# Seven edits at the seams of a four-layer kernel: weights on separate semaphores, an extra maximum behind the last power, turns ahead of products, the context in quarters

## The chip, the cores and the metric

The kernel runs on one core of one Trainium2 chip, in one launch. The metric is the device time in microseconds, the median over the runs. The core's engines each work through their own program: TensorE multiplies matrices, ScalarE and VectorE do the elementwise work and read TensorE's results in PSUM, GpSimd does a few operations here, and SP issues nearly all DMAs. The engines are held together by semaphores.

## The reference, cut to what matters

Eight sequences of 56 tokens of width 256 pass through four layers. Each layer adds an attention and then a feed-forward part to the tokens, each behind a layer norm. Float32 throughout.

```python
x, ctx_2048 = ...                     # (8, 56, 256), (8, 1500, 256)
# layer 0: attention over a window of the context, then a lookup feed-forward
h = x_norm @ W1.T                     # 256 -> 1024
h = gelu(round(h / 0.1) * 0.1)
x = x + h @ W2.T
# layer 1: attention over the context as memory; then 16 experts and a shared one
# layer 2: linear attention with feature maps, keys and values from the context
q = (x_norm @ Wq.T + bq) ; q_feat = feature_map(q @ Wqf.T)
x = x + (q_feat @ sum_kv / ...) @ Wo.T + bo
# then a feed-forward part on values rounded to fp8
scale = max(abs(x_norm)) / (448 * 6)  # over all tokens and columns
qx = fp8(x_norm / scale / scale_of_row); h = silu(gate) * up   # 256 -> 704
scale2 = max(abs(h)) / (448 * 6)      # over everything again
x = x + fp8(h / ...) @ fp8(w_down).T
# layer 3: full attention, 16 heads of 128, over 1500 context keys
p = softmax((x_norm @ Wq) @ (ctx @ Wk).T); x = x + (p @ (ctx @ Wv)) @ Wo
# then 8 experts and a shared one, top 2
```

## The kernel before

**Tokens.** Each sequence's 56 tokens stand padded in 64, two sequences to a tile, so the tokens are four tiles (PAIRS) of 128 rows by 256, in two halves a of two tiles. A stage's products mostly run over 448 or 512 token columns. The layer norm between stages is shared code: VectorE takes statistics (L225 to L230), GpSimd raises the variance to the power minus one half (L244, `ln_pool`), VectorE normalises (L237), TensorE turns the rows to columns (L257, `ln_tensor`) and ScalarE copies them out of PSUM (L266, `xn_cols`).

**Stages.** The kernel is a list of stages, written out by hand, each with one program per engine: window attention, lookup feed-forward, memory attention with the feature sums over the context, experts, linear attention, quantised feed-forward, full attention, experts, store. An engine runs its programs one after the other, and the order inside a program is the order of issue: a waiting instruction holds up all behind it on that engine. SP starts the loads of a stage when the stage before frees its memory (`core.freed`). `InOrder` is a helper by which an engine waits for its own previous instruction. `keep_busy(pe, n)` issues n products of 128x512 in bf16 on a tile that nobody reads (L250); such dummies stand at several seams.

**Lookup feed-forward.** SP loads W1 and W2 (L855, L856) on one semaphore `w_in`, and TensorE waits for both (L867) ahead of the first product. VectorE rounds (L904), ScalarE applies gelu (L889), and behind all of that come the products with W2.

**Linear attention.** SP loads `w_q`, `w_o`, `w_qf`, `b_q`, then `b_v` and `b_o` on one semaphore (L1422 to L1427), and TensorE and ScalarE wait for all six ahead of the queries. GpSimd has a maximum over partitions on a scratch tile `first_call` behind its powers (L1434). At the end VectorE adds the result to the tokens half by half, takes the statistics and normalises (L1528).

**Quantised feed-forward.** Behind the norm, VectorE takes each row's largest absolute value (L1821, two calls for the halves), reduces it to one per partition (L1810, L1811), and GpSimd takes the maximum over partitions (L1673), with a second one for the hidden values (L1675). On the hidden values TensorE, for each of four tiles i, turns the tile to columns once VectorE has rounded it (six transposes, L1731 to L1739, waiting for `hid_quant`), waits for ScalarE's and VectorE's copies (`hid_cols_ready`) and runs the tile's 12 products (L1744). 22 dummies stand ahead of the first turn.

**Full attention.** Float32 operands are split in two fp32r parts, hi (ScalarE casts) and lo (VectorE subtracts), and each product is run three times, hi by hi, lo by hi and hi by lo. Turns over the 16 heads come first, four weight buffers (WS) round robin: SP loads head n + 4 once head n's weights are split (`w_lo_ready`), TensorE makes the head's queries and folds the key weights in (L2021, L2031), ScalarE splits the weights (L2178) and copies, VectorE the same (L2283, L2288). The context of a sequence is loaded twice, as turned columns `ctx_t` (128 partitions) and as rows `ctx_r` (125 partitions by 12), 1500 KB each, into `raw_t` and `raw_r` (one tile name, a_raw). For sequence 0, SP issues `ctx_t[0]` behind the first four head weights (L1970), and ScalarE issues `ctx_r[0]` itself behind the first turn of four heads (L2208). The two context splits of sequence 0 (`split_turned`, L2166 and L2304) stand in the first turn, heads 0 and 1, and the three splits of its rows (`split_rows`, L2172 and L2309) in ScalarE's and VectorE's programs ahead of the first exponential and the first row maximum (L2345). Then, for each of eight sequences, come scores (L2056), maximum, exponential, turns (L2095), and the products with the rows (L2079). SP's loop loads sequence b's context while b - 1 is worked on.

```python
            for s in range(WS):
                weights(s, s)
            context_turned(0)
            ...
            with sp.Fori(1, turns) as i:
                next_weights(i)
            with sp.Fori(1, B) as b:
                context_turned(b)
                context_rows(b)
```

**Zeroes.** In full attention VectorE clears one row and two head parts (L2291, L2293) behind the split of the first head's weights.

## Time and profile before

| what | value |
|---|---|
| median of 3 runs | 1564.47 us (1562.83 to 1568.16) |
| profiled execution, its own time | 1565.26 us |
| its span | 1563.9 us |
| TensorE busy | 1469.4 us (94%), 10912 products |
| VectorE busy | 1037.5 us (66%) |
| ScalarE busy | 721.2 us (46%) |
| GpSimd busy | 217.3 us (14%) |
| DMA moved | 108.06 MB, mean 69 GB/s |
| chain that ended last | PE 75%, DVE 15%, issue 3%, ACT 3%, DMA 3% |

One execution was profiled, and the profile's times count from the span's start. PE is TensorE, DVE VectorE, ACT ScalarE, POOL GpSimd; a name with q behind it (SPq) is the engine's issuing side. Busy time says how long an engine had work, not that the work was on the path: for that there is the chain of waits, which follows the last instruction back to whatever released it. "issue" in the chain is time in which an engine waited for nothing that the profile shows. In a timeline row the bracket holds the engine's idle time ahead of the instruction and what released it; xN says how many instructions of a kind are merged. A windows row has the stretch and its length, each engine's busy microseconds in it with the number of instructions, in the order PE, PEld, DVE, ACT, POOL, and then the granted TensorE clock (1.00 is the full 2.4 GHz, 0.50 is 1.2 GHz), the busy share of the 16 DMA engines, and what they moved in GB/s.

### The profile page before, as it was taken

Reading aid. Unit: us, or ns where it says so; the run is one execution under the profiler, and the core shown is the slowest. Engines: PE = TensorE matmul, PEld = TensorE weight load, DVE = VectorE, ACT = ScalarE, POOL = GpSimd, SP = SyncE. Lnnn points to the kernel's source line nnn. Section 1 sums busy time; section 2 is a strip of 40 time slices with the busy share of each in tenths; the row PEclk is TensorE's granted clock in tenths of the full one; section 3 lists DMA queues with packets and bytes.
Section 4 is the critical chain, followed back from the end, with each engine's and each line's share of the span. In section 5 each row is a group of like instructions: output and inputs, shape, how many; then the busy total and the mean of one; then the engine's idle time right before and its main releaser. Section 6 shows DMA issues by size and latency. Waiting matters only on the chain.

```text
span 1563.9 us, 28243 instructions
## 1 busy us (share of the span) xinstructions
PE 1469.4 (94%) x10912; PEld 1249.6 (80%) x10912; DVE 1037.5 (66%) x1529; ACT 721.2 (46%) x1278; POOL 217.3 (14%) x220
## 2 busy tenths in 40 slices
PE   6997999999999899887899999999999999998998
PEld 3565677887877699675789999999999899797997
DVE  6674677789798766557775555555555555486775
ACT  2463355544544455323344545444444444464553
POOL 3520030004787000000000000000000000000000
PEclk9998999999999899979999999999999999998999
DMA  6213252131300333101411111111111120024441
GB/s 185 76 46 131 72 148 113 46 120 46 119 2 2 99 117 117 27 1 58 129 41 40 41 40 41 40 45 47 63 45 40 41 67 1 21 63 132 126 129 48
DMA packets 27782, 108.06 MB, mean 69 GB/s; under 512 B 5670, under 2 KB 7846, under 8 KB 23142
## 3 DMA queue, kind: packets, MB, share of 16 engines
q1 hardware_dynamic: 24068, 95.40, 18.3%
q0 software_dynamic: 2624, 7.77, 1.8%
q10 hardware_dynamic: 978, 3.31, 0.6%
q8 instruction: 82, 1.34, 0.4%
q14 instruction: 30, 0.25, 0.1%
HBM read 106.00 MB, written 0.46 MB: 68 GB/s over the span
## 4 chain that ended last, share of the span: by engine, by line
PE 75%; DVE 15%; issue 3%; ACT 3%; DMA 3%; POOL 0%; ACTq 0%; SPq 0%; DVEq 0%; POOLq 0%
PE psum L2079 14%; PE psum L2056 13%; PE psum L2536 10%; PE psum L2552 5%; PE psum L2095 4%; PE psum L1128 4%; PE psum L1110 3%; PE psum L1095 2%; DVE c_w_all L1366 2%; PE psum L1151 2%; PE psum L2144 1%; PE psum L2135 1%; PE psum L1079 1%; PE psum L2066 1%; DVE c_k_lo L1337 1%
## 5 line engine op out<-in xcount | busy, mean ns | idle before, releaser
L2079 PE MATMUL psum<-a_r_hi,a_p_store 125*128 125x256 f32 x1344 | 259.3, 278 | 3.3 <-issue 2.6
L2233 ACT CAST a_p_store<-psum 125x512 fp32r<-125x512 f32 x168 | 98.5, 586 | 288.6 <-PE psum L2095 283.7
L2079 PEld LDWEIGHTS psum<-a_r_hi,a_p_store 125*128 125x128 f32 x1344 | 215.6, 188 | 10.2 <-issue 3.2
L2367 DVE TENSOR_TENSOR a_p_store<-psum,a_p_store 125x512 fp32r<-125x512 f32 x168 | 116.1, 691 | 162.2 <-ACT a_p_store L2233 162.2
L2079 PE MATMUL psum<-a_r_lo,a_p_store 125*128 125x256 f32 x672 | 186.3, 277 | 0.0
L1229 ACT ACTIVATE c_feat<-psum 125x512 f32<-125x512 f32 x192 | 99.3, 603 | 97.7 <-PE psum L1128 95.5
L2079 PEld LDWEIGHTS psum<-a_r_lo,a_p_store 125*128 125x128 f32 x672 | 126.6, 188 | 6.2
L1366 DVE SCALAR_TENSOR_TENSOR c_w_all<-c_feat,c_mask_now,c_w_all 125x1024 f32<-125x1024 f32 x88 | 116.6, 1325 | 20.4 <-ACT c_feat L1229 17.2
L2056 PE MATMUL psum<-a_t_hi,a_q_hi 128*128 128x500 f32 x336 | 129.8, 442 | 0.1
L2345 DVE TENSOR_REDUCE a_neg_max<-psum 128x1 f32<-128x1500 f32 x56 | 96.3, 1720 | 22.5 <-DVE a_inv L2359 20.2
L1995 POOL COPY a_q_tile<-a_q_all 128x256 f32 (+1 forms) x56 | 31.1, 556 | 537.5 <-DVE a_q_lo L2321 481.6
L2056 PE MATMUL psum<-a_t_lo,a_q_hi 128*128 128x500 f32 x336 | 103.4, 389 | 0.0
L2056 PE MATMUL psum<-a_t_hi,a_q_lo 128*128 128x500 f32 x336 | 103.2, 388 | 0.0
L2095 PE MATMUL psum<-ident,a_prob 128*125 128x128 f32 x672 | 101.6, 273 | 1.7 <-DVE a_p_store L2367 1.2
L2536 PE MATMUL psum<-m_x_hi,m_w_hi 128*128 128x448 f32 x256 | 95.3, 372 | 2.1 <-DVE m_w_lo L2663 2.1
L2536 PE MATMUL psum<-m_x_lo,m_w_hi 128*128 128x448 f32 x256 | 94.5, 369 | 0.0
L2536 PE MATMUL psum<-m_x_hi,m_w_lo 128*128 128x448 f32 x256 | 94.5, 369 | 0.0
L2095 PEld LDWEIGHTS psum<-ident,a_prob 128*125 128x125 f32 x672 | 87.8, 187 | 3.6 <-issue 3.0
L2216 ACT ACTIVATE a_prob<-psum,a_neg_max 128x1500 f32<-128x1500 f32 x56 | 85.2, 1521 | 6.0 <-DVE a_neg_max L2345 6.0
L2669 DVE TENSOR_TENSOR m_prod<-m_gate_silu,psum 128x448 f32<-128x448 f32 x64 | 39.8, 621 | 64.0 <-ACT m_gate_silu L2620 64.0
L2056 PEld LDWEIGHTS psum<-a_t_hi,a_q_lo 128*128 128x128 f32 x336 | 63.2, 188 | 13.1
L2620 ACT ACTIVATE m_gate_silu<-psum 128x448 f32<-128x448 f32 x64 | 34.8, 544 | 81.2 <-PE psum L2536 81.2
(358 smaller groups left out, 3480.9 us busy)
## 6 DMA issues: line engine op xcount, KB each, us to landing
m_w<-in_m_pack SPq DMA_DIRECT2D x64, 448.0 KB, 3.3
c_ctx_t<-in_ctx_t SPq DMA_DIRECT2D x8, 1500.0 KB, 6.9
c_ctx_r<-in_ctx_r SPq DMA_DIRECT2D x8, 1500.0 KB
a_raw<-in_ctx_t SPq DMA_DIRECT2D x8, 1500.0 KB
a_raw<-in_ctx_r SPq DMA_DIRECT2D x7, 1500.0 KB
a_w<-in_a_w SPq DMA_DIRECT2D x32, 256.0 KB, 2.7
w_o<-in_w_o SPq DMA_DIRECT2D x1, 2048.0 KB, 15.5
f_w<-in_f_w SPq DMA_DIRECT2D x2, 1024.0 KB, 6.0
```

The costliest lines, as they stand in the source:

```text
L1128: ins = pe.matmul(ps[0:KP, bank_of(u, 2 * x + h), g * FH:(g + 1) * FH], k[r, g, t * KP:(t + 1) * KP], wt[r, h * FH:(h + 1) * FH], start=(y ...
L1229: act.activation(feat[:, u % 2, x, h, :], ps[0:KP, bank_of(u, 2 * x + h), :], ACT.Relu) \
L1366: dve.scalar_tensor_tensor(feat_sum[:, :, :], feat[:, u % 2, x, :, :], mask_now[:, t + x:t + x + 1], feat_sum[:, :, :], ALU.mult, ALU.add) ...
L2056: ins = pe.matmul(ps[:, 3 * (x % 2) + k, 0:KN], q[:, x % 2, c, :], t[:, b, c, k * KN:(k + 1) * KN], start=(m == 0), stop=(m == len(product ...
L2079: ins = pe.matmul(ps[:, 7, 0:D], p[:, t, :], v[:, t, :], start=(t == 0 and m == 0), stop=(t == KT - 1 and m == 2))
L2095: ins = pe.transpose(ps[0:KP, 6, y * P:(y + 1) * P], prob[:, x % 2, t * KP:(t + 1) * KP], core.ident[:, :])
L2216: act.activation(prob[:, x % 2, :].rearrange("p (k n) -> p k n", k=3), ps[:, 3 * (x % 2):3 * (x % 2) + 3, 0:KN], ACT.Exp, bias=neg_max[:, ...
L2233: act.copy(p_hi[:, 4 * u:4 * u + 4, :].rearrange("p t n -> p (t n)"), ps[0:KP, 6, :]).then_inc(p_hi_ready, 1)
L2345: dve.tensor_reduce(neg_max[:, x % 2:x % 2 + 1], ps[:, 3 * (x % 2):3 * (x % 2) + 3, 0:KN], AXIS.XY, ALU.max, negate=True).then_inc(maxed, 1)
L2367: dve.tensor_tensor(p_lo[:, p4, :].rearrange("p t n -> p (t n)"), ps[0:KP, 6, :], p_hi[:, p4, :].rearrange("p t n -> p (t n)").bitcast(F32 ...
L2536: ins = pe.matmul(packed(ps[:, 2 + 2 * k + s % 2, 0:TOK]), wt[:, s, at], tok(xt, c), start=(c == 0 and m == 0), stop=(c == DC - 1 and m == 2))
L2552: ins = pe.matmul(ps[:, c, 0:TOK], wt[:, s, at], h[:, s % 2, :], start=(first and m == 0), stop=(last and m == 2))
```

## The change

- **Lookup.** W1 and W2 get a semaphore each, and TensorE waits for W2 only behind the gelus.
- **Linear attention.** `w_q` and `b_q` are loaded first, on their own semaphore, and the queries wait for these two; TensorE waits for the other four ahead of the features. GpSimd's scratch maximum leaves this stage.
- **Quantised layer.** GpSimd clears the scratch tile ahead of its powers and runs a scratch maximum right behind the last power, ahead of the real one. The row peaks of the first two tiles are taken in the stage before, between the second half's statistics and its normalising; the last two stay. On the hidden tiles, TensorE's turn of tile i + 1 stands ahead of the products of tile i.
- **Full attention, loads of sequence 0.** SP issues, for each of the second four head weights, the weight and then a quarter of `ctx_t[0]` on a new semaphore `first_in`; then the remaining weights; then `ctx_r[0]`. ScalarE issues no load any more. ScalarE's and VectorE's splits of the turned context (heads 0 and 1 of the first turn) move to heads 0 and 1 of the last turn. The thresholds on `raw_in` are lower by one load.
- **Full attention, VectorE.** The clearing stands ahead of the first split of weights.
- **Full attention, end.** 14 dummies behind the last output products.

```diff
@@ -99,6 +99,7 @@
         self.idle = sb("idle", [P, 512], BF16)
+        self.row_peak = ctx.enter_context(nc.sbuf_tensor("row_peak", [P, PAIRS], F32))
         self.bn = sb("bn", [P, PAIRS, 6])
@@ -845,15 +846,15 @@
         sem = core.sem
-        w_in, up_mm, rounded, acted, out_mm = (sem("f_" + n) for n in
-                                               ("weights_in", "up_mm", "rounded", "acted", "out_mm"))
+        w1_in, w2_in, up_mm, rounded, acted, out_mm = (sem("f_" + n) for n in
+                                               ("w1_in", "w2_in", "up_mm", "rounded", "acted", "out_mm"))
         block = Stage(nc)
...
             sp.wait_ge(*core.freed)
-            sp.dma_start(w1[:, :, :], dram["f_w1"]).then_inc(w_in, DMA)
-            sp.dma_start(w2[:, :, :], dram["f_w2"]).then_inc(w_in, DMA)
+            sp.dma_start(w1[:, :, :], dram["f_w1"]).then_inc(w1_in, DMA)
+            sp.dma_start(w2[:, :, :], dram["f_w2"]).then_inc(w2_in, DMA)
             core.load_memory_inputs(sp)
@@ -864,7 +865,7 @@
             pe.wait_ge(core.ln_cols, core.cols_ready(k_ln))
-            pe.wait_ge(w_in, 2 * DMA)
+            pe.wait_ge(w1_in, DMA)
             for f in range(FT0):
@@ -873,6 +874,7 @@
             pe.wait_ge(acted, FT0)
+            pe.wait_ge(w2_in, DMA)
             for i in range(PAIRS):
@@ -1408,18 +1410,19 @@
         vals_t = sb("vals_t", [P, DC, T])
-        first_call = sb("first_call", [P, 2])
         sem = core.sem
-        w_in, q_mm, q_sb, feat_mm, feat_even, feat_odd, att_mm, divided, turned, turned_sb, out_mm = (sem("l_" + n) for n in (
-            "weights_in", "q_mm", "q_sb", "feat_mm", "feat_even", "feat_odd", "att_mm", "divided", "turned", "turned_sb",
+        wq_in, w_in, q_mm, q_sb, feat_mm, feat_even, feat_odd, att_mm, divided, turned, turned_sb, out_mm = (sem("l_" + n) for n in (
+            "wq_in", "weights_in", "q_mm", "q_sb", "feat_mm", "feat_even", "feat_odd", "att_mm", "divided", "turned", "turned_sb",
             "out_mm"))
-        loads = ((w_q[:, :, :], "l_w_q"), (w_o[:, :, :], "l_w_o"), (w_qf[:, :], "l_w_qf"), (b_q[:, :], "l_b_q"))
+        loads = ((w_qf[:, :], "l_w_qf"), (w_o[:, :, :], "l_w_o"))
         block = Stage(nc)
...
             sp.wait_ge(*core.freed)
+            sp.dma_start(w_q[:, :, :], dram["l_w_q"]).then_inc(wq_in, DMA)
+            sp.dma_start(b_q[:, :], dram["l_b_q"]).then_inc(wq_in, DMA)
             for dst, src in loads:
@@ -1429,10 +1432,6 @@
             core.ln_pool(pool, k_ln)
-            link = InOrder(pool, core.pool_step, core.pool_n)
-            link(pool.memset(first_call[:, 0:1], 0.0))
-            link(pool.partition_all_reduce(first_call[:, 1:2], first_call[:, 0:1], P, REDUCE.max))
-            core.pool_n = link.n
@@ -1440,12 +1439,13 @@
             pe.wait_ge(core.ln_cols, core.cols_ready(k_ln))
-            pe.wait_ge(w_in, n_in)
+            pe.wait_ge(wq_in, 2 * DMA)
             for g in range(2):
...
                 ins.then_inc(q_mm, 1)
+            pe.wait_ge(w_in, n_in)
             for p in range(HP):
@@ -1481,7 +1481,7 @@
             core.ln_scalar(act, k_ln)
-            act.wait_ge(w_in, n_in)
+            act.wait_ge(wq_in, 2 * DMA)
             for g in range(2):
@@ -1525,6 +1525,10 @@
                 core.row_stats(dve, link, a)
+                if a:
+                    dve.wait_ge(core.ln_rows, PAIRS * (k_ln + 1) + 2)
+                    link(dve.tensor_reduce(core.row_peak[:, 0:2], core.xn_rows[:, 0:2, :], AXIS.X, ALU.max,
+                                           apply_absolute_value=True))
                 core.norm_rows(dve, k_ln + 1, a)
@@ -1636,7 +1640,8 @@
         unit = sb("unit", [P, FF2])
-        row_peak = sb("row_peak", [P, PAIRS])
+        row_peak = core.row_peak
+        first_call = sb("first_call", [P, 2])
         all_peak = sb("all_peak", [P, 4])
@@ -1668,7 +1673,11 @@
         def _(pool):
+            link = InOrder(pool, core.pool_step, pool0)
+            link(pool.memset(first_call[:, 0:1], 0.0))
             core.ln_pool(pool, k_ln)
+            link(pool.partition_all_reduce(first_call[:, 1:2], first_call[:, 0:1], P, REDUCE.max))
+            core.pool_n = link.n
             pool.wait_ge(peak_known, 1)
@@ -1728,7 +1737,9 @@
             core.keep_busy(pe, 22)
-            for i in range(PAIRS):
+            def turn_hid(i):
                 pe.wait_ge(hid_quant, i + 1)
@@ -1737,6 +1748,11 @@
                 ins.then_inc(hid_turned, 1)
+            turn_hid(0)
+            for i in range(PAIRS):
+                if i + 1 < PAIRS:
+                    turn_hid(i + 1)
                 pe.wait_ge(hid_cols_ready, 2 * (i + 1))
@@ -1816,11 +1832,8 @@
-            for h in range(2):
-                rows = slice(2 * h, 2 * h + 2)
-                ins = dve.tensor_reduce(row_peak[:, rows], core.xn_rows[:, rows, :], AXIS.X, ALU.max,
-                                        apply_absolute_value=True)
-            link(ins)
+            link(dve.tensor_reduce(row_peak[:, 2:4], core.xn_rows[:, 2:4, :], AXIS.X, ALU.max,
+                                   apply_absolute_value=True))
             global_scale(row_peak, all_peak, peak_known, peak_all)
@@ -1926,13 +1939,13 @@
         w_in = [sem(f"a_w_in{s}") for s in range(WS)]
-        names = ("raw_in", "t_hi_ready", "t_lo_ready", "r_hi_ready", "r_lo_ready", "head_mm",
+        names = ("first_in", "raw_in", "t_hi_ready", "t_lo_ready", "r_hi_ready", "r_lo_ready", "head_mm",
                  "x_lo_ready", "w_hi_ready", "w_lo_ready", "head_hi_ready", "head_lo_ready",
...
                  "cleared")
-        (raw_in, t_hi_ready, t_lo_ready, r_hi_ready, r_lo_ready, head_mm,
+        (first_in, raw_in, t_hi_ready, t_lo_ready, r_hi_ready, r_lo_ready, head_mm,
          x_lo_ready, w_hi_ready, w_lo_ready, head_hi_ready, head_lo_ready,
@@ -1967,14 +1980,19 @@
                 weights(s, s)
-            context_turned(0)
...
                     weights(i * WS + s, s)
-            with sp.Fori(1, turns) as i:
+            for s in range(WS):
+                sp.wait_ge(w_lo_ready, Z + s + 1)
+                weights(WS + s, s)
+                part = slice(s % 2 * LK // 2, (s % 2 + 1) * LK // 2)
+                sp.dma_start(raw_t[:, s // 2, part], dram["ctx_t"][0][:, s // 2, part]).then_inc(first_in, DMA)
+            with sp.Fori(2, turns) as i:
                 next_weights(i)
+            context_rows(0)
             with sp.Fori(1, B) as b:
@@ -2152,6 +2170,7 @@
             output(H - 1, WS - 1)
+            core.keep_busy(pe, 14)
@@ -2161,13 +2180,16 @@
-                act.wait_ge(raw_in, DMA * (2 * b + 1))
+                if isinstance(b, int) and b == 0:
+                    act.wait_ge(first_in, DMA * WS)
+                else:
+                    act.wait_ge(raw_in, DMA * 2 * b)
                 act.wait_ge(score_mm, Z + RT * (b - 1))
...
-                act.wait_ge(raw_in, DMA * (2 * b + 2))
+                act.wait_ge(raw_in, DMA * (2 * b + 1))
                 act.wait_ge(mix_mm, Z + 3 * (RT * b - 1) + u + 1)
@@ -2196,16 +2218,12 @@
                     queries(n, s)
-                    if first and s < DC:
+                    if last and s < 2:
                         split_turned(0, 0, s)
-                    if last and s < 2:
                         split_queries(s, s)
...
             turn(0, first=True)
-            act.wait_ge(t_hi_ready, Z + 2)
-            act.wait_ge(t_lo_ready, Z + 2)
-            act.dma_start(raw_r, dram["ctx_r"][0]).then_inc(raw_in, DMA)
             with hinted_loop(act, 1, turns - 1) as i:
@@ -2287,10 +2305,10 @@
                                   head_hi[:, s % 2, 0:TOK].bitcast(F32), ALU.subtract).then_inc(head_lo_ready, 1)
-            split_weights(0, 0)
             link(dve.memset(zero[:, :], 0.0))
...
                 dve.memset(part[:, :, :].bitcast(F32), 0.0).then_inc(cleared, 1)
+            split_weights(0, 0)
             for a in range(2):
@@ -2329,9 +2347,8 @@
                         split_weights(n + 2, (s + 2) % WS)
-                    if first and s < DC:
+                    if last and s < 2:
                         split_turned(0, 0, s)
-                    if last and s < 2:
                         split_queries(s, s)
...
             with hinted_loop(dve, 1, turns - 1) as i:
```

## Rows read from the trace of the kernel before

**Rows 1.** Chain of waits at three seams; columns: start us, us, what.

```profile
142.79 7.01 DMA f_w<-in_f_w
...
650.23 4.92 DMA b_o<-in_l_b_o
...
689.00 3.47 issue
...
755.95 10.32 DMA a_w<-in_a_w
...
775.87 1.22 PE psum L2031 x6
```

**Rows 2.** View of line 855, the load of the first lookup weights.

```profile
DMA to landing us min/median/max: 4.9/4.9/4.9
```

**Rows 3.** Timeline of ScalarE: start us, us, operation, idle before.

```profile
146.72 0.58 ACT L266 COPY xn_cols<-psum 128x512 f32<-128x512 f32 x1 [3.26 <-PE psum L257]
```

**Rows 4.** Windows: stretch, us, busy per engine, PEclk, DMA share, GB/s.

```profile
149.94:156.10 6.16, 6.16 (x9) 2.88 (x10) 1.68 (x4) 0.58 (x1) 0.00 (x0) 0.50 1.00 397
```

**Rows 5.** Timeline of ScalarE ahead of the linear attention's queries.

```profile
653.67 0.58 ACT L266 COPY xn_cols<-psum 128x512 f32<-128x512 f32 x1 [0.35 <-PE psum L257]
```

**Rows 6.** Timeline of GpSimd, linear attention to quantised layer.

```profile
658.65 0.38 POOL L1434 PARTITION_ALL_REDUCE l_first_call<-l_first_call  x1 [6.24 <-issue]
...
685.83 0.69 POOL L244 TENSOR_TENSOR rstd<-var_eps,minus_half 128x2 f32<-128x2 f32 x1 [2.72 <-DVE var_eps L230]
692.48 0.38 POOL L1673 PARTITION_ALL_REDUCE q_all_peak<-q_all_peak  x1 [5.95 <-issue]
```

**Rows 7.** Timeline of VectorE, the row peaks.

```profile
687.33 1.28 DVE L1821 TENSOR_REDUCE q_row_peak<-xn_rows 128x2 f32<-128x512 f32 x2
```

**Rows 8.** Timeline of VectorE and TensorE, hidden tiles.

```profile
721.52 0.89 DVE L1860 TENSOR_TENSOR q_hid<-q_hid,q_unit 128x704 f32<-128x704 f32 x1
...
727.48 0.89 DVE L1860 TENSOR_TENSOR q_hid<-q_hid,q_unit 128x704 f32<-128x704 f32 x1
...
732.30 1.84 PE L1744 MATMUL psum<-q_wd_cols,q_hid_cols 128*128 128x256 f32 x12 [0.99 <-ACT q_hid_cols L1795]
```

**Rows 9.** Windows, quantised layer: two sparse stretches, one after the first.

```profile
694.04:698.80 4.76, 1.18 (x7) 0.84 (x8) 4.52 (x12) 0.58 (x1) 0.00 (x0) 1.00 0.00 0
698.80:702.20 3.40, 3.40 (x14) 3.33 (x14) 1.53 (x4) 0.58 (x1) 0.00 (x0) 0.50 0.00 0
717.79:721.36 3.57, 0.88 (x7) 0.61 (x6) 3.43 (x5) 2.56 (x6) 0.00 (x0) 1.00 0.00 0
```

**Rows 10.** Timeline of VectorE and TensorE, start of the heads.

```profile
738.36 0.69 DVE L2283 TENSOR_TENSOR a_t_lo<-a_w,a_t_hi 128x512 fp32r<-128x512 f32 x1 [0.49 <-ACT a_t_hi L2178]
...
743.04 0.68 PE L2021 MATMUL psum<-a_p_store,a_t_hi 128*128 128x448 f32 x2 [1.44 <-DVE a_p_store L2297]
...
745.67 0.68 DVE L2283 TENSOR_TENSOR a_t_lo<-a_w,a_t_hi 128x512 fp32r<-128x512 f32 x1
```

**Rows 11.** View of tile a_raw: min/median/max ns, first and last start.

```profile
L2304 DVE TENSOR_TENSOR a_t_lo<-a_raw,a_t_hi x16: 1708/1711/1722, 748.0 to 1261.6; 128x1500 fp32r<-128x1500 f32 x16
```

**Rows 12.** Timeline of VectorE, end of the heads.

```profile
794.38 3.89 DVE L2309 TENSOR_TENSOR a_r_lo<-a_raw,a_r_hi 125x1024 fp32r<-125x1024 f32 x3
798.19 1.71 DVE L2345 TENSOR_REDUCE a_neg_max<-psum 128x1 f32<-128x1500 f32 x1
```

**Rows 13.** Timeline of SP, the next sequence's rows.

```profile
843.79 0.30 SPq L1967 DMA_DIRECT2D a_raw<-in_ctx_r  x1
```

**Rows 14.** Window behind that issue.

```profile
844.50:857.00 12.50, 12.50 (x89) 11.34 (x87) 6.19 (x10) 4.26 (x9) 0.80 (x2) 1.00 0.31 124
```

**Rows 15.** Windows at the starts of the two expert layers.

```profile
528.20:534.90 6.70, 5.25 (x14) 4.72 (x15) 6.00 (x9) 4.23 (x7) 0.00 (x0) 0.50 0.89 293
...
1405.30:1408.78 3.48, 0.15 (x2) 0.00 (x0) 3.27 (x13) 0.00 (x0) 0.80 (x2) 1.00 0.44 118
1408.78:1419.00 10.22, 9.36 (x34) 8.24 (x35) 8.24 (x17) 6.34 (x9) 0.68 (x1) 0.50 0.69 242
```

## The prediction

> **What bounds the kernel now.** The page first: TensorE is busy through most of the span, so time can come only from work that it waits for, or does at half clock. Then the chain of waits, from top to bottom, because the change touches seams between stages and no long loop. At those seams it names a weight load ahead of the lookup layer, a bias load ahead of the linear attention's queries, 3.47 us in which GpSimd waits for nothing visible, and a head weight 10.32 us on its way [rows 1]. Then the timeline, engine by engine, around each seam, and windows for the granted clock and the DMA share. All numbers are of one profiled execution: 1565.26 us, 1563.9 of it the span. That is 0.8 above the median of the three timed runs, 1564.47; I sum differences and take them from the median.
>
> **a. Lookup weights on two semaphores.** TensorE waits for both loads, the second issued 142.79 and 7.01 on its way [rows 1], and starts at 149.94. The first landed 4.9 after its issue at 142.4, at 147.3 [rows 2]; ScalarE's copy of the normalised columns ends at 146.72 + 0.58 = 147.3 [rows 3]. Start at 147.4: 2.5 less. The first 6.2 us of products ran at half clock [rows 4]; an earlier, unbroken start may leave that sooner, so I take -2.6 (-2.0 if VectorE, which paces the later products, gives some back, to -3.1). The second weights are there at 149.8, before they are used.
>
> **b. Query weights first.** The products wait for the last of six loads, 650.23 + 4.92 = 655.2 [rows 1]; the columns are ready at 653.67 + 0.58 = 654.25 [rows 5]. -0.9 (-0.5 if the tiny bias, now second in SP's queue, is late). The features start only after four query products' time and want the other four loads, which land as today; hidden.
>
> **c. The extra maximum.** The real one has its input at 689.0 and starts 3.47 later [rows 1]. Since when does GpSimd count? From the end of the last power, 685.83 + 0.69 = 686.52, it is idle 5.95 until 692.48; ahead of the first maximum, which waits for nothing but a memset, it was idle 6.24 [rows 6]. The two agree, so the time already runs from the power, beside VectorE's work, and a maximum put in between starts no sooner than 692.48. It adds its 0.38 [rows 6] and a semaphore: +0.5 (+0.8 if what is now the first maximum takes 6.24). Half of the row peak (1.28 for both [rows 7]) moves into VectorE's wait for that power, 0.69 long: 0.64 fits; without that cover it costs 0.6. The input comes earlier, but the maximum is late anyway: 0.
>
> **d. Turns ahead of products.** Today the last tile's turn queues behind the third tile's products. The last hidden tile is ready at 727.48 + 0.89 = 728.4, the last products end at 732.30 + 1.84 = 734.1 [rows 8]. In the new order come, from 728.4, one turn of 0.88 and two products of 1.84: 733.0, so -1.1. But the first tile's products no longer stand between the first and second turns: from the dummies' end at 717.8 to the second tile at 721.52 + 0.89 = 722.4 [rows 8] are 4.6 us with one turn of 0.88 in them. There is a stretch like it: 694.04 to 698.80, 4.76 us with 1.18 of work, and behind it 3.4 us at half clock; today's sparse stretch at the tiles, 3.57 us with 0.88, kept the full clock [rows 9]. If the level falls at about 722, 3.3 to 6.8 us (the lengths of half clock in rows 4 and 9, rounded out) run at half: 1.1 to 3.0 lost after some slack, so d is 0 to +1.9, and -1.1 without a fall. I take +0.5.
>
> **e. Clearing ahead of the first split.** VectorE idles 0.49 for ScalarE's copy of the first weights (738.36), then splits, then clears [rows 10]. The clearing now fills that: -0.5 (-0.3 to -0.6). For f's frame I set the first product of the heads, 743.04 [rows 10], to 743.0 - 1.1 - 0.5 = 741.4; d's fall of the clock, if it comes, shifts all of it.
>
> **f. Context in quarters, rows last.** From the first product to the first row maximum are 743.04 to 798.19, 55.2 us [rows 10, 12]. What goes is the bare part of the head weight's 10.32 [rows 1], which queued behind the rows' load, and two context splits in the first turn. What comes is those splits in the last turn, and the rows' load only behind them. The third head's weights are split 745.67 - 743.04 = 2.6 after the first product [rows 10], so at 744.0; a steady head takes two groups of six products, 2 x 1.22 = 2.44 [rows 1]; twelve on: 773.3. Then 0.6 to end that weight split, the first context split 1.71 [rows 11], a head's step of 2.5, the second 1.71: 779.8, say 780. Only now may SP issue the rows. That load is the slow one: issued at 843.79 [rows 13], it moves 124 GB/s at 0.31 of the DMA engines until 857.0 [rows 14], 13.2 us, where 16-engine loads move 397 [rows 4]. Rows in SBUF at 793.3. ScalarE's first copy of a part, about 1, and VectorE's three splits, 3.89 [rows 12]: the first maximum at 798.3, 56.9 from the first product, with rounding +1.9. So f eats what it frees: the heads end near 785, nine earlier than today, and then VectorE and ScalarE, which have the row splits queued ahead of maximum and exponential, stand until the rows land. Bounds: +1.0 (a load of 12.3) to +3.5 (a weight or the load late by 1.6). The quarters themselves, 384 KB with 256 KB of weights per 2.44 us, are 262 GB/s, under the 397; a weight is wanted some 5 us after its issue; hidden.
>
> **g. Cold restart.** The two score tiles, 36 products of 500 columns, take 36 x 1.22 / 6 x 500 / 448 = 8.2 us: done by 793, and TensorE is idle until about 802. It idled 1405.30 to 1408.78 and then had half clock for 10.2 us [rows 15], so the attention starts at half. VectorE's maxima pace the first tile there, most is slack: +0.6 (0 to +1.5).
>
> **h. Fourteen dummies behind the attention.** That idle stretch [rows 15] is what they fill: 14 x 0.22 = 3.1 us end at 1408.4, ahead of the turns, which wait for the norm; they hide wholly. Do they keep the clock? The earlier expert stage is the test: there TensorE worked up to the seam and still had half clock from 528.2 to 534.9 [rows 15], behind turns, tiny gate products and a wait. So I expect turns and gate products faster, VectorE's weight split binding next, and the fall a little later: -0.9 (0 to -2.7, if the level stays up).
>
> **Sum.** -2.6 - 0.9 + 0.5 + 0.5 - 0.5 + 1.9 + 0.6 - 0.9 = -1.4: 1563.1 from the median, about 1563.9 for a run like the profiled one. Its own range is 1560 to 1567.
>
> **Rivals.** R1, the extra maximum does what its place suggests: it pays, and the real one waits for its input alone. The 3.47 and 0.5 go: 1563.1 - 4.0 = 1559.1. For it: 6.24 may be a colder call than 3.47. Against it: 5.95 and 6.24 agree if counted from the engine's last work [rows 6]. Chance 0.07. The Trainium skill, GPSIMD Engine Reference, section Instruction dispatch, lets the first call to freshly loaded code pay about 6 us; charged behind the wait for the input, that rule would start the real maximum at 695, and the row has 692.48.
>
> R2, the rows' load is off the path, the splits wait for nothing: first maximum at 785 + 3.9 = 789, 9.3 earlier, and no cold restart: 1563.1 - 9.3 - 0.6 = 1553.2. For it: today the rows were there when asked for. Against it: then they were issued some 40 us ahead, and now 13.2 us stand against 5 us of heads left [rows 13, 14]. Chance 0.12. By the Trainium skill, DMA: Bandwidth & Descriptors, section Why a DMA increments its semaphore by 16 and not by 1, a load runs on the largest number of engines up to 16 that divides its outer size, for 125 partitions 5; the trace's 0.31 agrees, and with it an idle DMA system doesn't speed this load.
>
> R3, the slower side: half clock. Its place is the turn of the hidden tiles, 4.6 sparse microseconds, and the same price falls due at the other two restarts: d +1.9, g +1.5, h 0, together 3.2 more: 1566.3, above the 1564.5 of before. It decides once the level has fallen before the second turn and stays down past about 727. For it: [rows 9]; against it: half clock there ended after 3.4 us. Chance 0.25.
>
> **How the numbers follow.** The forecast has 0.56. A measurement of this kernel tells 0.3%, 4.7 us, from no change: faster is below 1559.8, slower above 1569.2. Faster: R2 (0.12), half of R1 (0.03), a tenth of the forecast (0.05): 0.20. Slower: a third of R3 (0.08) and 0.03 of the forecast for unknowns: 0.11. Same: 0.69. The range leaves out R2 and R3's tail: 1558 to 1568.
>
> **What would show it.** a: first lookup product near 147.4. b: query products right behind the columns' copy. c: two maxima back to back, the first some 6 us behind the last power. d: last products 4.6 us behind the last hidden tile, and the clock of that stretch. f: rows issued behind the second context split, ScalarE's wait for them near 8 us the longest of the stage, none left for a head weight. g: half clock as the attention begins. h: no idle before the last norm's turns, yet a fall soon after. I am wrong if nothing waits for the rows (R2) or the real maximum starts within 1 us of its input (R1).

## The result: 0.42% faster, and the profile after

The changed kernel takes 1558.47 us (median of 6 runs, 1557.97 to 1562.14), the kernel before, run beside it, 1566.28 us (6 runs). The ratio is 0.9958 with an interval of 0.9942 to 0.9973, so 4.2 to 9.1 us less. A second comparison, on another chip and with 12 runs, gave 1562.0 against 1565.14, ratio 0.9966 (0.9947 to 0.9985). The forecast had 1.4 us less, counted from 1564.47, the median of before over three runs; over six runs that median is 1.8 higher.

The page of the changed kernel's profiled execution (its own time 1560.91 us, one of the longer two of its six):

```profile
span 1559.6 us, 28259 instructions
...
PE 1466.9 (94%) x10926; PEld 1247.7 (80%) x10926; DVE 1036.9 (66%) x1529; ACT 721.7 (46%) x1278; POOL 215.6 (14%) x220
...
PE 76%; DVE 15%; ACT 3%; issue 3%; DMA 2%; POOL 0%; ACTq 0%; DVEq 0%; SPq 0%; POOLq 0%
```

The page shows 14 products more (the dummies) and otherwise almost the same work: the change is in the waits. The chain of waits at the end of the heads (start us, us, what):

```profile
767.03 1.16 DVE a_q_all L2333 x2
...
768.78 1.63 DVE a_t_lo L2322
...
772.95 1.64 DVE a_t_lo L2322
774.65 13.62 DMA a_raw<-in_ctx_r
788.30 1.05 ACT a_r_hi L2194
789.38 1.93 DVE a_r_lo L2327 x2
```

The late head weight of [rows 1] is gone. In its place the chain goes through the two context splits in the last turn and then through 13.62 us of the rows' load. That is step f as it was forecast. ScalarE's timeline has the same wait, the longest of the stage, and longer than the 8 us of the forecast:

```profile
788.30 2.94 ACT L2194 CAST a_r_hi<-a_raw 125x1024 fp32r<-125x1024 f32 x3 [13.25 <-DMA a_raw<-in_ctx_r]
```

The windows of the changed kernel where the granted clock was low, and the one of the rows' load (columns as in [rows 4]):

```profile
146.20:149.70 3.50, 3.50 (x6) 1.53 (x6) 3.14 (x2) 0.68 (x1) 0.00 (x0) 0.51 1.06 446
163.00:167.00 4.00, 4.00 (x13) 3.17 (x12) 3.59 (x3) 3.28 (x5) 0.00 (x0) 0.57 0.00 0
667.80:675.10 7.30, 5.20 (x13) 3.91 (x14) 3.05 (x8) 1.07 (x2) 0.00 (x0) 0.55 0.01 2
716.80:720.30 3.50, 3.50 (x17) 3.33 (x18) 3.33 (x5) 1.42 (x4) 0.00 (x0) 0.58 0.00 0
...
1409.50:1415.94 6.44, 5.74 (x16) 5.12 (x16) 4.18 (x10) 3.30 (x5) 0.00 (x0) 0.50 0.63 217
```

```profile
775.00:787.50 12.50, 11.08 (x48) 8.86 (x48) 4.34 (x8) 0.05 (x1) 0.74 (x2) 1.00 0.32 124
```

The first is [rows 4] after the change: half clock for about 3.5 us instead of 6.2 and more. The second is new. The third was some 17 us of half clock in the kernel before. The fourth is the fall of the clock that step d spoke of. The last is [rows 14] again, now on the path. Behind it TensorE's idle time ends, and the attention starts at half clock (timeline and window):

```profile
796.19 1.22 PE L2113 MATMUL psum<-ident,a_prob 128*125 128x128 f32 x4 [9.50 <-ACT a_prob L2234]
```

```profile
791.40:801.60 10.20, 5.41 (x17) 4.68 (x18) 6.10 (x8) 6.02 (x9) 0.40 (x1) 0.50 0.43 151
```

**How the gain was split.** Single runs of one kernel lie up to 13 us apart (before: 1559.21 to 1571.99 over 32 runs), and medians still differ by some 2 us, because parts that no step touches scatter: the first stage ended between 140.96 and 144.86 us (the lookup weights' issue), and the attention from the third row maximum to the last load of rows took 453.1 to 456.2 us at full clock, and 455.9 to 458.7 in the three profiles in which the clock fell once in it, for some 3 us. So each step is measured in its own stretch, between two instructions that the trace shows, and over all profiles of this study (this one, before's, and those of the twelve kernels below). "With" and "without" say whether a kernel has the step:

| step | stretch | without, mean (number) | with, mean (number) | step | forecast |
|---|---|---|---|---|---|
| a | issue of W1 to first product of the memory stage | 38.52 (3) | 35.82 (11) | -2.70 | -2.6 |
| b | end of the columns' copy to VectorE's first addition of the linear attention | 25.86 (3) | 23.14 (11) | -2.73 | -0.9 |
| c | end of the last power to VectorE's scale of the maximum | 6.37 (4) | 6.53 (8) | +0.16 | +0.5 |
| d | that scale to the end of the hidden tiles' products | 41.22 (5) | 39.98 (8) | -1.24 | +0.5 |
| e | that end to the first product of the heads | 8.89 (4) | 8.75 (10) | -0.15 | -0.5 |
| f | that product to the first row maximum | 54.65 (5) | 56.93 (6) | +2.28 | +1.9 |
| g | first to third row maximum | 11.04 (5) | 11.61 (6) | +0.57 | +0.6 |
| h | VectorE's first addition behind the attention to the first expert product | 10.36 (5) | 9.72 (9) | -0.65 | -0.9 |

The sum is -4.5, ratio 0.9972, inside both intervals; the forecast's sum was -1.4. (One kernel without d, turns_again, had 42.48 and is left out of the 41.22. "With" in f and g leaves out the three kernels below that alter when or how the rows are loaded, and "with" in c the two without the extra maximum.)

Two checks on the table. Put together from it, the ratio of each of the other kernels lies inside its interval below, but for one, turns_in_order, which is taken up at step d. And two means hide a spread: g is 11.60 to 11.94 us in five of its six kernels and 11.03 in the sixth, and e without the step is 8.76 in two kernels and 8.90 and 9.15 in the other two.

### The profile page after: what moved, and what is told of

Its sections match the earlier page's. It is cut to its first block, busy times and chain, and to the rows that moved or that the text cites. A ratio compares the mean times of both kernels' runs of the same rounds, so it can differ in the third digit from the quotient of the medians.

```text
span 1559.6 us, 28259 instructions
## 1 busy us (share of the span) xinstructions
PE 1466.9 (94%) x10926; PEld 1247.7 (80%) x10926; DVE 1036.9 (66%) x1529; ACT 721.7 (46%) x1278; POOL 215.6 (14%) x220
## 4 chain that ended last, share of the span: by engine, by line
PE 76%; DVE 15%; ACT 3%; issue 3%; DMA 2%; POOL 0%; ACTq 0%; DVEq 0%; SPq 0%; POOLq 0%
PE psum L2097 14%; PE psum L2074 13%; PE psum L2553 10%; PE psum L2569 5%; PE psum L2113 4%; PE psum L1130 4%; PE psum L1112 3%; PE psum L1097 2%; DVE c_w_all L1368 2%; PE psum L1153 2%; PE psum L2162 1%; PE psum L1081 1%; PE psum L2153 1%; PE psum L2084 1%; DVE c_k_lo L1339 1%
```

## The experiments

Twelve kernels, each in the form of "the kernel before with one step" or "the changed kernel with one step undone or altered". The ratios stand against the kernel before on the same chip.

| kernel | median us | before us | ratio | interval |
|---|---|---|---|---|
| old_context | 1559.12 | 1565.96 | 0.9957 | 0.9941 to 0.9973 |
| rows_120 | 1560.07 | 1565.96 | 0.9960 | 0.9947 to 0.9973 |
| no_extra_max | 1561.54 | 1565.96 | 0.9972 | 0.9958 to 0.9986 |
| a_only | 1563.36 | 1565.96 | 0.9986 | 0.9970 to 1.0001 |
| rows_early | 1549.07 | 1565.06 | 0.9896 | 0.9874 to 0.9919 |
| b_only | 1563.70 | 1565.06 | 0.9991 | 0.9975 to 1.0007 |
| turns_in_order | 1565.17 | 1565.06 | 0.9998 | 0.9984 to 1.0013 |
| no_end_dummies | 1562.42 | 1565.06 | 0.9976 | 0.9960 to 0.9993 |
| changed_again | 1562.00 | 1565.14 | 0.9966 | 0.9947 to 0.9985 |
| turns_again | 1565.32 | 1565.14 | 0.9994 | 0.9976 to 1.0012 |
| query_dummies | 1566.13 | 1565.14 | 0.9997 | 0.9979 to 1.0014 |
| best | 1554.19 | 1565.14 | 0.9903 | 0.9876 to 0.9929 |

### Step f: the context of sequence 0

**old_context** puts the loads and splits of before into the changed kernel.

```diff
             for s in range(WS):
                 weights(s, s)
+            context_turned(0)
...
-                part = slice(s % 2 * LK // 2, (s % 2 + 1) * LK // 2)
-                sp.dma_start(raw_t[:, s // 2, part], dram["ctx_t"][0][:, s // 2, part]).then_inc(first_in, DMA)
...
-            context_rows(0)
...
+            act.dma_start(raw_r, dram["ctx_r"][0]).then_inc(raw_in, DMA)   # behind ScalarE's first turn
```

> The changed kernel with the context of sequence 0 loaded as before (whole turned context behind the first four head weights, its splits in the first turn, rows issued by ScalarE behind it). Theory F (steps f and g hold): in the profile of the changed kernel f cost 1.75 us and the cold restart 0.65, so undoing them gives back 2.4: 1556.1 against 1558.5 of the changed kernel, and the first row maximum comes 55.2 us behind the first head product, with a late head weight of some 3 bare us in the heads again and no wait of ScalarE for the rows. Rival: the quarters are what made the kernel faster than forecast (a head weight is no longer late, and the half clock behind it goes); then undoing them costs 3 to 5 us: 1562 to 1563.5.

From the first head product to the first row maximum it took 54.85 us (54.65 on average over the five kernels with the old loads), and the third maximum followed after 11.04 instead of 11.6. The head weight is late again, in its chain of waits:

```profile
731.79 7.22 DMA a_raw<-in_ctx_t
...
750.63 12.38 DMA a_w<-in_a_w
```

Theory F holds in the stretch: steps f and g cost 2.9 us together (2.28 + 0.57), and the old loads give it back. In the whole time, 1559.12 is between the two answers (1556.1 and 1562), and its interval of plus or minus 2.5 us does not separate them; the rival's 3 to 5 us are excluded by the stretch.

**rows_120** loads the rows in two pieces.

```diff
-            context_rows(0)
+            sp.wait_ge(t_hi_ready, Z + 2)
+            sp.wait_ge(t_lo_ready, Z + 2)
+            sp.dma_start(raw_r[0:120], dram["ctx_r"][0][0:120]).then_inc(raw_in, DMA)
+            sp.dma_start(raw_r[120:KP], dram["ctx_r"][0][120:KP]).then_inc(raw_in, DMA)
```

> The changed kernel, but the rows of sequence 0 are loaded in two pieces, 120 and 5 partitions, instead of one of 125. Theory: the load takes 13.6 us because 125 partitions run on 5 of the 16 DMA engines; 120 run on 15, so 1440 KB at 15/16 of 397 GB/s take about 4 us and 4.5 with the start: the first row maximum comes 9 us earlier behind the first head product (48 instead of 56.9), most of the cold restart goes too: 1558.5 - 9.5 = 1549. Rival: the load is limited by something else (its source, its 12 KB per partition), takes 12 to 14 us as before, and the time stays at 1558.5. A middle way: 8 us, 1553.

The first row maximum came 54.02 us behind the first head product: 2.9 earlier, not 9. Both row loads together took 10.3 us to land, not 4.5. The load in the chain of waits of rows_120, ScalarE's wait in its timeline, and its windows of this load and of the next one, the turned context of sequence 1:

```profile
777.68 10.32 DMA a_raw<-in_ctx_r
```

```profile
788.02 2.94 ACT L2197 CAST a_r_hi<-a_raw 125x1024 fp32r<-125x1024 f32 x3 [10.38 <-DMA a_raw<-in_ctx_r]
```

```profile
778.20:785.50 7.30, 7.20 (x32) 5.94 (x33) 3.74 (x7) 0.00 (x0) 0.75 (x2) 1.00 0.95 207
793.60:799.00 5.40, 3.09 (x9) 2.67 (x10) 3.40 (x5) 3.00 (x5) 0.40 (x1) 0.55 0.78 284
```

The DMA engines are now busy at 0.95 instead of 0.32, and the load moves 207 GB/s instead of 124: three times the engines for 1.7 times the rate. I had worked with the 397 GB/s of [rows 4]. By the Trainium skill, DMA: Bandwidth & Descriptors, section Why a DMA increments its semaphore by 16 and not by 1, a load takes the largest number of engines up to 16 that divides its outer size, so 120 partitions take 15 engines and 125 take 5; the shares agree with that. Divided by the share, the 5 engines moved 388 GB/s, the 15 engines 218, and the turned context, of the same size and 12,000 bytes a partition instead of 12,288, 364. So neither the rows as a source nor 12 KB a partition is slow by itself. Why the same rows on 15 engines go at little more than half the rate for each engine is open; no run here separates it.

**rows_early** leaves the load as it is and asks for it sooner.

```diff
-                    if last and s < 2:
-                        split_turned(0, 0, s)
+                    if i == 2 and s < 2:          # ScalarE and VectorE, third turn; turns written out
+                        split_turned(0, 0, s)
+                    if last and s < 2:
                         split_queries(s, s)
```

> The changed kernel, but the two splits of the turned context stand in the third of the four turns of heads instead of the last; SP's order is unchanged, so the rows are issued when the third turn's splits are done, about 28 us behind the first head product instead of 38.8, and behind the last head weight in the queue. Theory F (the rows' load is the path in the changed kernel): they land some 42 us behind the first head product, before the heads end at 44 to 45; the first row maximum comes 47.5 us behind the first head product instead of 56.9, and the half clock at the start of the scores goes (0.65 more): 10 us faster than the changed kernel, 1549, ratio to before 0.989. Rival: the splits hold up the heads more in the third turn, or a head weight is late behind the rows, and half of it is lost: 1554. Rival: nothing waits for the rows in truth, 1558.5 as the changed kernel.

1549.07 us. In its profile SP issues the rows 28.7 us behind the first head product (733.65), the first row maximum comes 47.75 behind it, the third 11.03 later. Timelines of SP, ScalarE and VectorE of rows_early:

```profile
762.32 0.30 SPq L1980 DMA_DIRECT2D a_raw<-in_ctx_r  x1
```

```profile
776.90 2.95 ACT L2194 CAST a_r_hi<-a_raw 125x1024 fp32r<-125x1024 f32 x3 [2.96 <-DMA a_raw<-in_ctx_r]
```

```profile
777.98 3.50 DVE L2326 TENSOR_TENSOR a_r_lo<-a_raw,a_r_hi 125x1024 fp32r<-125x1024 f32 x3 [0.65 <-ACT a_r_hi L2194]
781.40 1.71 DVE L2360 TENSOR_REDUCE a_neg_max<-psum 128x1 f32<-128x1500 f32 x1
```

ScalarE's wait fell from 13.25 to 2.96 us, and VectorE, which has the row splits behind the heads' work, waits 0.65. The stretches say 9.2 us for f and 0.6 for g: the load of the rows was the path, and the cold restart of TensorE followed from it. Writing the turns out is a second change in this kernel, but not the cause: the heads took 42.5 us from their first product to their last, against 42.7 in the changed kernel. The time is 16 us under the kernel before, and some 10 under the changed one.

### Steps a and b: weights on their own semaphores

**a_only** is the kernel before with two semaphores for the lookup weights.

```diff
-            pe.wait_ge(w_in, 2 * DMA)
+            pe.wait_ge(w1_in, DMA)
...
             pe.wait_ge(acted, FT0)
+            pe.wait_ge(w2_in, DMA)
```

> The kernel before with step a alone, two semaphores for the lookup weights. Theory: the first lookup product comes 5.0 us behind the first weight load's issue (7.5 before), 2.5 earlier; the clock returns to full sooner, and VectorE, which paces the later products, or a second fall of the clock in the products with W2 gives part back. 1566.3 - 2.4 = 1563.9. Rival: the gain at the start is all eaten by the fall of the clock in the second half (the profile of the changed kernel shows half clock at 163 to 167 us): 1565.5 to 1566.3.

The first product came 4.89 us behind the issue instead of 7.5. To the first product of the memory stage it is 36.19: 2.3 less than without. The second fall of the clock is there (the products with W2 took 15.42 instead of 13.73), and the earlier end of the first pays for it. The time, 2.6 less by the medians, agrees with the theory, but its interval reaches just over 1: it is the stretch that excludes the rival.

**b_only** is the kernel before with the query weights first.

```diff
-            pe.wait_ge(w_in, n_in)
+            pe.wait_ge(wq_in, 2 * DMA)
             for g in range(2):
...
+            pe.wait_ge(w_in, n_in)
             for p in range(HP):
```

> The kernel before with step b alone (query weights and their bias first, on their own semaphore; the queries wait for these two). Forecast of b: the queries come 0.96 earlier behind the columns' copy, and that is all: 1565.0 against 1566.0. Rival, from the profiles so far: from the columns' copy to VectorE's first addition of the result are 26.0 and 25.5 us in the two kernels with the old loads, and 22.9 to 23.2 in the four with the new ones, 1.9 more than b's 0.96; if b brings it (the half clock in the features, 17 us in the kernel before, shrinks to 8), the stretch is 23.1 us here too, and the time 1563.2. If another part does (the scratch maximum gone from this stage, say), it stays near 25.

The stretch is 23.11: the rival's number. TensorE's 128 small products behind the features (timeline, first the kernel before, then b_only):

```profile
662.82 9.55 PE L1459 MATMUL psum<-kv_sums,l_feat_t 128*64 128x34 f32 x128 [1.93 <-DVE l_feat_t L1503]
```

```profile
662.59 6.18 PE L1462 MATMUL psum<-kv_sums,l_feat_t 128*64 128x34 f32 x128 [1.93 <-DVE l_feat_t L1506]
```

The same products, the same 1.93 us of wait before them, 3.4 us less. The windows of the two over these stretches:

```profile
664.67:681.74 17.07, 15.24 (x113) 13.30 (x113) 10.54 (x31) 1.07 (x2) 0.00 (x0) 0.50 0.01 2
```

```profile
662.59:668.70 6.11, 6.11 (x128) 6.07 (x129) 3.88 (x14) 0.00 (x0) 0.00 (x0) 1.00 0.01 3
```

So step b alone brings the full clock in the small products: they took 6.18 us in all eleven profiles with it, and 9.29 to 9.68 in the three without. The 1.0 us by which the queries come earlier is about a third of what it gives. The whole time, 1563.70, does not tell the two answers apart.

**query_dummies** asks why: the kernel before, with the wait ahead of the queries filled.

```diff
             core.ln_tensor(pe, k_ln)
+            core.keep_busy(pe, 8)
             pe.wait_ge(core.ln_cols, core.cols_ready(k_ln))
             pe.wait_ge(w_in, n_in)
```

> The kernel before with 8 dummies behind the turns of the norm ahead of the linear attention's queries (0.22 us each, 1.8 in all, beside the 1.65 that TensorE waits for the loads). Theory K: it is TensorE's wait ahead of the queries that brings the long half clock in the linear attention (its 128 small products took 9.55 us in the kernel before, 6.18 with b), so with the wait filled they take 6.2 although the loads are as before: from the columns' copy to VectorE's first addition 24.2 us instead of 26.0, and 1.7 faster. Rival: the half clock comes from the gaps further on (the features' own waits), and the stretch stays at 25.5 to 26.0.

Theory K falls. TensorE's timeline in query_dummies:

```profile
652.79 1.89 PE L250 MATMUL psum<-idle 128*128 128x512 bf16 x8
654.59 3.67 PE L1447 MATMUL psum<-xn_cols,l_w_q 128*128 128x512 f32 x8
658.19 2.00 PE L1454 MATMUL psum<-l_q_t,l_w_qf 32*128 32x512 f32 x16
662.13 9.68 PE L1460 MATMUL psum<-kv_sums,l_feat_t 128*64 128x34 f32 x128 [1.94 <-DVE l_feat_t L1504]
```

TensorE works without a gap from the last turns to the queries, the spacing behind them is that of b_only within a tenth, and still the small products run at half clock; the stretch is 26.1. That b brings the full clock is shown; by what, stays open.

### Step c: the extra maximum

```diff
-            link = InOrder(pool, core.pool_step, pool0)
-            link(pool.memset(first_call[:, 0:1], 0.0))
             core.ln_pool(pool, k_ln)
-            link(pool.partition_all_reduce(first_call[:, 1:2], first_call[:, 0:1], P, REDUCE.max))
-            core.pool_n = link.n
```

> The changed kernel without the extra maximum and its memset. Theory C (GpSimd's time to the first maximum counts from its last power): the real maximum starts 5.8 to 6.0 us behind the end of the last power, and what follows it comes 0.4 earlier behind that power: 1558.1. Rival R1 (the extra maximum takes the load of code away from the real one, which would count from its own input): the real maximum starts some 6 us behind its input, which is 1.9 us behind the power's end, so about 1.5 to 2 us later than in the changed kernel: 1560.3.

GpSimd's timeline, first the changed kernel, then no_extra_max:

```profile
679.99 0.69 POOL L245 TENSOR_TENSOR rstd<-var_eps,minus_half 128x2 f32<-128x2 f32 x1 [2.72 <-DVE var_eps L231]
686.49 0.38 POOL L1679 PARTITION_ALL_REDUCE q_first_call<-q_first_call  x1 [5.82 <-issue]
686.97 0.35 POOL L1682 PARTITION_ALL_REDUCE q_all_peak<-q_all_peak  x1
```

```profile
682.11 0.69 POOL L245 TENSOR_TENSOR rstd<-var_eps,minus_half 128x2 f32<-128x2 f32 x1 [2.72 <-DVE var_eps L231]
688.58 0.38 POOL L1678 PARTITION_ALL_REDUCE q_all_peak<-q_all_peak  x1 [5.79 <-issue]
```

Theory C holds: the first maximum starts 5.8 us behind the last power, with or without a scratch one, close to the 5.95 of [rows 6]; over all kernels it is 5.5 to 6.0. The extra one then costs 0.48 from start to start; from the power to VectorE's scale it is 6.53 with it (6.38 to 6.75 in the eight kernels) and 6.20 and 6.21 without it, 0.3 us. The interval of the whole time does not resolve 0.3 us: 1561.54 stands 3 us above the changed kernel's first median and 0.5 below its second. R1 is out: it had the real maximum start with its input, or by the expectation some 6 us behind it, and it starts 3.8 us behind it in no_extra_max and 3.5 in the kernel before.

### Step d: turns ahead of products

```diff
-            turn_hid(0)
             for i in range(PAIRS):
-                if i + 1 < PAIRS:
-                    turn_hid(i + 1)
+                turn_hid(i)
```

> The changed kernel with step d undone: the turn of a hidden tile stands behind the products of the tile before again. Theory D (the reordering takes one tile's products out of the tail, and its fall of the clock costs nothing): from the 22 dummies' start to the end of the last product 21.2 us as in the kernel before, instead of 20.0; 1.2 slower: 1559.7. Rival (the forecast: the fall of the clock eats the gain): 20.0 or less, equal or faster, 1558 to 1558.5.

> The changed kernel with step d undone once more, beside the changed kernel on the same chip. Theory D: 1.2 slower than the changed kernel, and the stretch from VectorE's scale of the maximum to the end of the hidden tiles' products is 41.2 instead of 40.0. Rival: the first comparison (0.9998 against 0.9958) is no scatter and d is worth 3 us or more, in clock falls further on that the one profile did not catch.

> The changed kernel once more, on the same chip as the next one. From the stretches of the profiles (a -2.8, b -2.7, c +0.1, d -1.2, e -0.2, f +2.4, g +0.5, h -0.7) the sum is -4.6 against the kernel before: ratio 0.9971. Rival: the first comparison's ratio of 0.9958 (-6.6) holds and something outside these stretches gives another 2 us: 0.9958 or less again.

turns_in_order has 41.20 us in the stretch, as the kernel before; turns_again 42.48, because there the clock fell at the tiles too. The changed kernel's timeline of TensorE:

```profile
713.81 0.87 PE L1748 MATMUL psum<-ident,q_hid 128*128 128x128 f32 x6 [1.78 <-DVE q_hid L1873]
716.78 1.54 PE L1748 MATMUL psum<-ident,q_hid 128*128 128x128 f32 x6 [2.10 <-DVE q_hid L1873]
717.98 2.63 PE L1760 MATMUL psum<-q_wd_cols,q_hid_cols 128*128 128x256 f32 x12
720.54 0.87 PE L1748 MATMUL psum<-ident,q_hid 128*128 128x128 f32 x6
...
723.55 3.60 PE L1760 MATMUL psum<-q_wd_cols,q_hid_cols 128*128 128x256 f32 x24
```

and that of turns_again:

```profile
716.16 2.65 PE L1758 MATMUL psum<-q_wd_cols,q_hid_cols 128*128 128x256 f32 x12 [0.99 <-ACT q_hid_cols L1809]
718.74 1.54 PE L1748 MATMUL psum<-ident,q_hid 128*128 128x128 f32 x6
721.27 1.85 PE L1758 MATMUL psum<-q_wd_cols,q_hid_cols 128*128 128x256 f32 x12 [0.99 <-ACT q_hid_cols L1809]
```

In the new order the clock did fall, as I had feared: the second turn takes 1.54 instead of 0.87 and the first tile's products 2.63 instead of 1.84. In all eight profiles of the new order the clock is low from about 9 to 10 us behind the start of the 22 dummies. But the last hidden tile is only ready at 722.7, when all of that is over, and from there the end comes in 4.5 us. The slack is about used up: TensorE reaches the last turn 0.2 to 0.4 us behind that tile in the eight profiles. In the old order each turn waits behind products and each product 0.99 us for a copy, so the same fall is paid: 1.3 us in turns_again, the one of six profiles of the old order that has it there.

Theory D holds in the stretch. In whole times the two pairs are further apart, 1565.17 and 1565.32 in the old order against 1558.47 and 1562.00, and on the one chip where both orders ran the ratios are 0.9994 and 0.9966: 3.3 us by the medians, with intervals that overlap. The fall of turns_again makes it 2.6 in that pair of profiles (42.48 against 39.86). By the table a kernel with every step but d would stand at 0.9979; turns_in_order, at 0.9984 to 1.0013, lies just above that. So the whole times may hold more for d than its stretch, and where that would be is not shown: the rival of turns_again is not excluded. The changed kernel once more gave 0.9966, between the two answers that had been set down (0.9971 and 0.9958): not told apart.

### Step h: the dummies at the end

```diff
             output(H - 1, WS - 1)
-            core.keep_busy(pe, 14)
```

> The changed kernel with step h undone (no dummies behind the attention). Forecast of h: 0.9 slower without: first expert product 10.4 us behind VectorE's first addition instead of 9.7. Rival, from the profiles so far: the 0.7 is there, but the stretch from the first expert product to the last silu is 136.9 and 137.1 us without dummies and 138.1 to 138.4 in three of four profiles with them, so the clock falls once more later; then undoing h costs 0.7 and gives 1.2 back: 1558, half a microsecond faster.

The 0.7 is there (10.37 against 9.72). For the rival there is no support: the stretch from the first expert product to the last silu is 136.7 to 137.1 us or 137.9 to 138.5 in kernels with the dummies and without (138.36 here, 138.38 in b_only, 136.70 in no_extra_max). It is the short one in two of five kernels without the dummies and in one of nine with them, so h alone does not decide it. TensorE's timeline in no_end_dummies:

```profile
1407.39 3.58 PE L2538 MATMUL psum<-m_gate,xn_cols 128*128 128x8 f32 x16 [0.68 <-ACT xn_cols L267]
1410.82 0.72 PE L2552 MATMUL psum<-m_x_hi,m_w_hi 128*128 128x448 f32 x1
```

and in the changed kernel:

```profile
1407.10 1.95 PE L2539 MATMUL psum<-m_gate,xn_cols 128*128 128x8 f32 x16 [0.68 <-ACT xn_cols L267]
1410.20 0.71 PE L2553 MATMUL psum<-m_x_hi,m_w_hi 128*128 128x448 f32 x1 [1.15 <-DVE m_w_lo L2680]
```

The gate products gain 1.6 us at full clock, and then the first expert product waits 1.15 for VectorE's weight split, and runs at half.

### A last version

**best** is rows_early without the extra maximum, with dummies in TensorE's gaps ahead of the lookup.

```diff
-            core.ln_tensor(pe, k_ln)
+            core.ln_tensor(pe, k_ln, between=11)      # 11 dummies between the halves
+            core.keep_busy(pe, 3)
             pe.wait_ge(core.ln_cols, core.cols_ready(k_ln))
             pe.wait_ge(w1_in, DMA)
```

> The changed kernel with the splits of the turned context in the third turn, without the extra maximum, and with 11 dummies between the two halves of the norm's turns and 3 behind them ahead of the lookup products (TensorE waits 2.8 and 0.8 us there). Theory: to the splits' 1549.1 the missing maximum gives 0.1 to 0.3, and the dummies keep the full clock in the first lookup products, which ran at half for 3.4 to 7 us: from the first lookup product to the memory stage's first product 29.3 instead of 29.9 to 31.6, so 0.5 to 2 more: 1547.5. Rival: VectorE paces those products and nothing comes of it, 1549; or the fall of the clock moves to the products with W2 as in five of the nine profiles and nothing is won either.

One profile of each: the first lookup products gained 1.5 us (14.62 to the first one with W2, 16.14 in rows_early), and those with W2 gave 1.7 back (15.41 against 13.73). That is the rival's answer, though six of the ten kernels with step a and without these dummies have the second fall too, so that they moved it is not shown. TensorE's timeline in best:

```profile
147.30 12.27 PE L876 MATMUL psum<-xn_cols,f_w 128*128 128x448 f32 x32 [0.41 <-DMA f_w<-in_f_w]
161.92 15.77 PE L883 MATMUL psum<-f_w,f_act_t 128*128 128x256 f32 x64 [2.35 <-ACT f_act_t L894]
```

The ratio is 0.9903 against 0.9896 for rows_early, with intervals that overlap: no gain is shown, and rows_early, the simpler one, stands as the version to keep.

## Why the prediction was right, and where it was not

The time lay in the range, but at its edge (1558.47, low end 1558), and on the side to which I had given 0.20: faster by more than 0.3%. That it lay inside is partly luck: the measured ratio of 0.9958 on 1564.47, the median that the forecast started from, would be 1557.9. The mechanisms of f, g, a, c and h were the ones that happened, a's with a cancellation in it; b had the wrong size and d the wrong sign because of the clock, and c and e came to a third of their terms.

**a**, forecast -2.6, measured -2.70. The start moved by 2.5 as worked out from [rows 1 to 3]. That the whole term fits is a cancellation: the earlier end of the first fall of the clock gave 1.2 us, where the term had 0.1, and a second fall in the products with W2, which I had not seen and which came in seven of eleven profiles, took 1.1.

**b**, forecast -0.9, measured -2.73. This is the largest miss. The wait that went was sized rightly: the queries came 1.0 earlier. The step that failed is what it left out: the text spoke only of what the features wait for, and put any change of the half clock behind them, 17 us in the kernel before, at nothing without a reason. With b that half clock begins some 8 us later behind the features' start and lasts 6.8 us, and the 128 small products stand ahead of it. A fall of the clock right behind a seam that is moved needed bounds of its own; "-0.5" as the only other end was too narrow.

**c**, forecast +0.5, measured +0.16 in the stretch and 0.3 against the kernels without the maximum. The reading that GpSimd counts from its last power was right to 0.4 us: 5.5 to 6.0 over all kernels, where the text had 5.95.

**d**, forecast +0.5, measured -1.24. The fall of the clock was forecast and came. What failed is its price: I set "1.1 to 3.0 lost after some slack" and took +0.5. The slack was as large as the loss. The last hidden tile comes from VectorE, at 2.97 us a tile, and the work at half clock ended before it was ready; counting to that tile, the 4.6 us of the text (4.5 measured) hold at either clock.

**e**, forecast -0.5, measured -0.15. The step that failed is the wait that the clearing was to fill: VectorE's idle time behind the norm is still there, now ahead of the clearing. VectorE's timeline in the changed kernel:

```profile
731.35 0.48 DVE L2308 MEMSET a_zero<- 1x512 f32 x1 [0.47 <-issue]
```

Without e the idle time there was 0.49, 0.35, 0.74 and 0.34 us (before, b_only, a_only, query_dummies), and only the first and the third were slower than the kernels with e, in which the first product comes 8.75 us behind the stage before every time. What VectorE does in those 0.47 us, the profile does not show.

**f**, forecast +1.9, measured +2.28. The path held from step to step: second context split ready at 38.7 us behind the first head product (38.6 in the text), rows issued 38.8 behind it, landed 13.6 later (13.2), first maximum 56.9 behind it, the number of the text. The text's own numbers, 56.9 and 55.2, give 1.7, and it wrote +1.9 "with rounding"; the kernels without f took 54.65 on average where the one profile had 55.15, and that is the rest. One size on the way was off: ScalarE waited 13.25 us and not 8, because its last copy of the heads ended 39 us behind the first product; it is VectorE that worked until 43.9, and it waited 9.60.

**g**, forecast +0.6, measured +0.57; one of the six kernels with the same half clock lost nothing. **h**, forecast -0.9, measured -0.65, with VectorE's weight split binding next, as said.

**The rivals.** R1 falls by the two profiles of GpSimd: without the extra maximum the real one starts no later behind the power. R2 falls for this kernel, and its arithmetic came true in another: with the load off the path, rows_early gains 9.2 and 0.6, where R2 had 9.3 and 0.6. R3's half clock at the hidden tiles came before the second turn, but was over before the last tile and took only slack; at the other two restarts g and h stayed near their terms. The chances were the weak part: each term's clock was taken as a risk only, and b shows that it can be a gain.

## What to carry to other kernels

When a load is moved behind work that frees its buffer, time it from the new issue to its landing and compare with the work that is left in front of its reader; here 13.6 us against 5, and moving the freeing work one turn forward was worth 10 us. When a short wait at a seam goes, look at the granted clock of the stretch behind it before setting the gain at the wait's length, and give both signs. And price a fall of the clock to the next instruction that comes from another engine: ahead of it, it may cost nothing.

## What the runs showed of the hardware

- A load of 125 partitions ran at a DMA share of 0.32 and 124 GB/s; the same bytes as 120 and 5 partitions at 0.95 and 207 GB/s; a load of the same size over 128 partitions at 0.78 and 284 GB/s. More engines were not proportionally more rate for these rows, and the reason is open.
- The same 128 products of 34 columns took 9.55 us or 6.18 us behind the same wait of 1.93 us, in kernels that differ in which loads TensorE's queries, some 8 us earlier, had to wait for. Filling that earlier wait with dummies left them at 9.68.
- The attention, which no step touches, took 453.1 to 456.2 us from execution to execution with the clock at 1.00, and up to 458.7 where the clock fell once in it: more scatter than most steps here are worth, and the reason to measure steps in their own stretch.
